# Two attention layers on one core: score matmuls spread over each slot by estimated tensor time

### Which function is being tuned?

```python
x = x + _layernorm(_L0_attn_ref(_layernorm(x), Wq, bq, Wk, bk, Wv, bv, Wo, bo))   # causal
x = x + _layernorm(_L0_ffn_ref(_layernorm(x), g_info, W_qkv, W_proj, b_proj))     # two classes

# _L0_attn_ref
scores = jnp.einsum('bhqd,bhkd->bhqk', q, k) / jnp.sqrt(jnp.float32(HEAD_DIM))
scores = jnp.where(mask, scores, jnp.float32(NEG))
out = jnp.einsum('bhqk,bhkd->bhqd', jax.nn.softmax(scores, axis=-1), v)
return out.transpose(0, 2, 1, 3).reshape(batch, seq, D_MODEL) @ Wo.T + bo

# _L0_ffn_ref
pos = sim > 0.9        # sim: mean cosine of the heads' queries to g_info, scaled to 0..1
x_pos, x_neg = masked_attn(pos), masked_attn(~pos)
reg_out = (x_pos[:, :REG] + x_neg[:, :REG]) * 0.5
tok_out = jnp.where(pos[:, :, None, None], x_pos[:, REG:], x_neg[:, REG:])
```

### Which lines change?

In each slot all work other than S, the small steps included, is now put into one list in its old order. The scores S are laid between its members at equal distances of estimated tensor time: with n scores, number k (from 0) stands ahead of the first member whose middle lies at or beyond k/n of the slot's estimated total, and what is left comes at the end. Before, S alternated with ST and PV by count alone, and the small steps came behind them.

```diff
+PE_WORK = {"mT": 0.4, "OT": 0.7, "oT": 0.7, "xT": 0.7, "y": 1.0, "q": 0.9, "k": 0.9, "sx": 0.9, "n_eT": 0.3, "n_o": 0.3,
+           "n_sum": 0.2}
+
+
+def pe_work(step, causal):
+
+    queries = S - 128 * step.kb if causal else S
+    if step.kind == "ST":
+        return 0.22 * queries * len(exp_uses(causal, step.kb)[step.use][0]) / 512
+    if step.kind == "PV":
+        return 0.95 * queries / 512
+    return 1.0 + step.two if step.kind == "tok" else PE_WORK.get(step.kind, 0.0)
+
+
+def spread(maxima, others, causal):
+
+    steps, left, spent = [], list(maxima), 0.0
+    total = sum(pe_work(o, causal) for o in others)
+    for o in others:
+        work = pe_work(o, causal)
+        while left and (len(maxima) - len(left)) * total <= (spent + work / 2) * len(maxima):
+            steps.append(left.pop(0))
+        steps.append(o)
+        spent += work
+    return steps + left
...
             maxima = [] if last and m + 2 >= STEPS else [Step("S", m + 2, use=n) for n in MAXIMA_AT[causal][kb]]
-            placed = [(n / len(maxima), 0, n) for n in range(len(maxima))] + [((n + 0.5) / len(others), 1, n)
-                                                                             for n in range(len(others))]
-            steps += [(maxima, others)[which][n] for _, which, n in sorted(placed)]
-            steps += load[1:2]
+            others += load[1:2]
             if kb == 1 and not (last and m + 1 == STEPS):
-                steps.append(Step("mT", m + 1))
+                others.append(Step("mT", m + 1))
             if kb == 2 and (m > 0 or not first):
-                steps.append(Step("OT", m - 1))
+                others.append(Step("OT", m - 1))
...
-            steps += work_of(POST_EVEN, 0, True, slot) + (work_of(PREP2_EVEN, 0, True, slot) if causal else [])
+            others += work_of(POST_EVEN, 0, True, slot) + (work_of(PREP2_EVEN, 0, True, slot) if causal else [])
+            steps += spread(maxima, others, causal)
```

More of the change, by code:

```diff
@@ L165, in turn_steps @@
             maxima = [] if last and m + 2 >= STEPS else [Step("S", m + 2, use=n) for n in MAXIMA_AT[causal][kb]]
-            placed = [(n / len(maxima), 0, n) for n in range(len(maxima))] + [((n + 0.5) / len(others), 1, n)
-                                                                             for n in range(len(others))]
-            steps += [(maxima, others)[which][n] for _, which, n in sorted(placed)]
-            steps += load[1:2]
+            others += load[1:2]
             if kb == 1 and not (last and m + 1 == STEPS):
-                steps.append(Step("mT", m + 1))
+                others.append(Step("mT", m + 1))
             if kb == 2 and (m > 0 or not first):
-                steps.append(Step("OT", m - 1))
+                others.append(Step("OT", m - 1))
             if causal and not first:
-                steps += work_of(PREP2_EVEN, -2, True, slot + SLOTS)
+                others += work_of(PREP2_EVEN, -2, True, slot + SLOTS)
             if causal and not last:
-                steps += work_of(PREP1_EVEN, 2, False, slot)
+                others += work_of(PREP1_EVEN, 2, False, slot)
             if not first:
-                steps += work_of(POST_ODD, -1, True, slot) + (work_of(PREP2_ODD, -1, True, slot) if causal else [])
+                others += work_of(POST_ODD, -1, True, slot) + (work_of(PREP2_ODD, -1, True, slot) if causal else [])
             if causal and not last:
-                steps += work_of(PREP1_ODD, 3, False, slot)
+                others += work_of(PREP1_ODD, 3, False, slot)
             if not causal:
-                steps += work_of(NEG_EVEN, 0, True, slot) + work_of(NEG_ODD, 1, True, slot)
-            steps += work_of(POST_EVEN, 0, True, slot) + (work_of(PREP2_EVEN, 0, True, slot) if causal else [])
+                others += work_of(NEG_EVEN, 0, True, slot) + work_of(NEG_ODD, 1, True, slot)
+            others += work_of(POST_EVEN, 0, True, slot) + (work_of(PREP2_EVEN, 0, True, slot) if causal else [])
+            steps += spread(maxima, others, causal)
     return steps
```

### Where does the old version spend its time?

One profiled execution on the slowest core, in us unless ns is written; L12 is line 12 of the kernel. 1 busy time (PEld: TensorE's weight loads), 2 busy tenths in 40 slices (PEclk: granted clock), 3 DMA queues, 4 the chain that ended last, 5 costly groups with the idle time before them and its releaser, 6 DMA issues. The chain is left out here.

```text
span 1004.5 us, 20601 instructions
## 1 busy us (share of the span) xinstructions
PE 844.3 (84%) x5765; PEld 369.9 (37%) x5765; DVE 738.1 (73%) x1630; ACT 608.1 (61%) x1161; POOL 320.4 (32%) x623
## 2 busy tenths in 40 slices
PE   2079999888888898898823699999999999999994
PEld 1034554444444454454320133333333333333331
DVE  3175877786958787777165788898989798989852
ACT  1136776566656666666520177777777777777783
POOL 3243545454544554535341101121212121212020
PEclk9578999899999999999865599999999999999998
DMA  4422412325242242402145002011020202030000
GB/s 125 120 71 71 121 34 72 94 60 128 65 109 59 57 118 57 118 13 55 26 109 129 2 2 53 20 39 44 15 69 12 70 11 69 11 70 12 3 12 10
DMA packets 53015, 58.68 MB, mean 58 GB/s; under 512 B 8672, under 2 KB 43312, under 8 KB 52912
## 3 DMA queue, kind: packets, MB, share of 16 engines
q1 hardware_dynamic: 51952, 56.68, 22.3%
q10 hardware_dynamic: 960, 0.79, 0.2%
HBM read 29.35 MB, written 27.30 MB: 56 GB/s over the span
## 5 line engine op out<-in xcount | busy, mean ns | idle before, releaser
L856 DVE TENSOR_REDUCE nm<-work 128x1 f32<-128x512 f32 (+3 forms) x864 | 518.8, 660 | 95.7 <-PE work L615 58.8
L761 ACT ACTIVATE E<-st 128x512 f32<-128x512 f32 (+1 forms) x864 | 448.5, 589 | 160.5 <-PE st L634 148.1
L611 PE MATMUL work<-kk,qpad 98*128 98x512 bf16 (+3 forms) x1024 | 341.0, 355 | 39.5 <-DMA kk<-k_scr 15.4
L634 PE MATMUL st<-qpad,kk 101*128 101x512 bf16 (+3 forms) x1024 | 298.0, 347 | 26.8 <-ACT E L761 14.4
L652 PE MATMUL pv<-E,vpad 128*32 128x512 f32 (+3 forms) x2048 | 235.7, 533 | 10.3 <-POOL E L1016 7.4
L611 PEld LDWEIGHTS work<-kk,qpad 98*128 98x128 bf16 x1024 | 101.2, 99 | 179.0 <-DVE nm L856 88.3
L634 PEld LDWEIGHTS st<-qpad,kk 101*128 101x128 bf16 x1024 | 92.0, 99 | 136.7 <-ACT E L761 68.9
L1016 POOL TENSOR_SCALAR_AFFINE_SELECT E<-E 128x512 f32<-128x512 f32 x128 | 81.7, 639 | 159.4 <-ACT E L761 159.0
L615 PE MATMUL work<-tri_sb,id 128*128 128x128 bf16 x512 | 99.4, 224 | 0.0
L1027 POOL CAST nms<-nm 128x16 bf16<-128x16 f32 x64 | 13.0, 203 | 253.0 <-DVE nm L856 253.0
L775 ACT COPY mT<-work 12x512 bf16<-12x512 bf16 x64 | 36.7, 574 | 71.3 <-PE work L623 71.3
(11 more groups left out here) (115 smaller groups left out, 685.9 us busy)
## 6 DMA issues: line engine op xcount, KB each, us to landing
q_scr<-parts SPq DMA_DIRECT2D x192, 64.0 KB, 2.0
k_scr<-parts SPq DMA_DIRECT2D x192, 64.0 KB, 2.0
qpad<-q_scr SPq DMA_DIRECT2D x64, 192.0 KB, 4.8
kk<-k_scr SPq DMA_DIRECT2D x32, 384.0 KB, 6.5
x_all<-x SPq DMA_DIRECT2D x8, 256.0 KB, 5.5
out<-x_all SPq DMA_DIRECT2D x8, 256.0 KB, 2.3
qpad<-mT ACTq DMA_DIRECT2D x64, 12.0 KB
pen<-m_scr SPq DMA_DIRECT2D x8, 80.0 KB, 4.2
```

The source lines that it names most:

```text
L611: mm = nc.tensor.matmul(o, qpad[0:MAX_ROW, par, c, h, i * 128:(i + 1) * 128], kk[0:MAX_ROW, par, p * S:p * S + keys], start=True, stop=not ...
L634: mm = nc.tensor.matmul(bank[:, a * queries:(a + 1) * queries], kk[0:ROWS, par, p * S + kb * 128:p * S + (kb + 1) * 128], qpad[0:ROWS, par ...
L761: nc.scalar.activation(E[:, kb, heads[0]:heads[-1] + 1, 0:queries], src, ACT.Exp, scale=SCALE).then_inc(g["exp_done"], 1)
L856: nc.vector.tensor_reduce(nm[:, m % 2, i, heads[0]:heads[-1] + 1], src, AX.X, ALU.max, negate=True).then_inc(g["max_done"], 1)
```

### How fast was the old version?

| What | us |
| --- | --- |
| Median of 3 runs | 1012.75 (1006.53 to 1015.58) |
| Profiled execution, its own time | 1006.19 |
| Span of the profile | 1004.5 |
| PE busy | 844.3 (84%) |
| PE weight loads busy | 369.9 (37%) |
| DVE busy | 738.1 (73%) |
| ACT busy | 608.1 (61%) |
| POOL busy | 320.4 (32%) |

### What was predicted before the run?

The prediction took TensorE to bound the second (non-causal) phase, so a new stall in its queue costs its full length unless it replaces another. Its terms, 17 + 6 - 11 = +12 us, gave 1025 us, range 1000 to 1045.

### Did it help?

The kernel now needs 4.5% more time.

The changed kernel takes 1050.86 us (median of 4 runs, 1048.31 to 1051.66) where the kernel before takes 1014.16 us (4 runs, 1006.53 to 1016.33): a ratio of 1.0448, 95% interval 1.0393 to 1.0503. It is 4.5% slower, with the same instructions.

What follows compares the result with a forecast made beforehand.

Steps and rivals of the forecast that it cites:

- the discount in the non-causal phase: Non-causal slots: 0.22 us wait before the fourth transposed score, at most 28 us over 128 slots; three fifths taken, 17 us.
- the causal phase at 6 us: Causal phase: the same bunching hits the 64 slots with four transposed scores, at 0.1 us each, 6 us.
- 11 us given back by VectorE: Score matmuls no longer in one burst: banks held by VectorE cost less, 11 us given back.

### Why the prediction had the direction right and the size wrong

**The measured outcome.** The change made the kernel slower by 4.5% (1014.16 to 1050.86 us), and the main cause is the fourth transposed-score matmul of each slot. Transposed scores have three PSUM banks, so the fourth takes the bank of the first and waits until ScalarE has read it for the exponential: 1.07 us after the first one starts, made of 0.42 us until the exponential starts, its 0.60 us, and 0.05 us to the next weight load. Before, two score matmuls stood between the first and the fourth, five matmuls of 0.22 us in all, and the bank came free just in time. Counting tensor time evenly over the slot left one of them or none in nearly every slot, and TensorE, which takes its matmuls in order, stood for about 0.2 us where one was left. With two score matmuls put between the first and the fourth again, and the small work left where the change put it, the kernel took 1011.48 us beside 1004.98 for the kernel before on the same chip: all but 6.5 us of the loss gone. With the fourth moved back behind a second score matmul instead, and everything else where the change put it, it took 1000.13 us beside 1005.35: the whole loss gone. With one score matmul less between them in the old order, small work untouched, it took 1032.91 us beside 1004.98.

**The mechanism was right.** The prediction named this wait, and 0.22 us for a slot with one score matmul left. A slot of the changed kernel's trace shows the fourth's start at 732.59 us where its turn came at 732.39. So the direction was not luck; the sizes of all three terms of the sum (+17, +6, -11 us) were off. In what follows, a matmul's delay is how far it starts beyond the shortest usual distance from the start of the one ahead.

**First step that failed: the discount in the non-causal phase.** The bound was 128 slots times 0.22, 28 us, and the prediction took three fifths of it, 17 us, since VectorE already delayed part of the slots. That phase lost 29.8 us; the fourth transposed score alone was delayed by 25.7 us more (7.2 to 32.9). The slots that waited for VectorE hid little of the stall. The profile before had a sign of it: TensorE was at its limit in the phase, with matmuls in flight for 119.62 of 120 us. The other 4 us of the 29.8 are not this stall: with two score matmuls between the first and the fourth again, the phase still took 416.4 us beside 412.2.

**Second step: the causal phase at 6 us.** It lost 13.9 us. All four transposed scores stood together in many slots, so the fourth waited longer than in the other phase: in the slots with four it was delayed by 32.7 us in all, against 16.9. The prediction priced these 64 slots at 0.1 us each, lower than the slots of the other phase, though it had seen that the bunching was denser here.

**Third step: 11 us given back by VectorE.** The prediction expected evenly spaced score matmuls to wait less for VectorE to free their banks. They did not: by their starts they were delayed by 26 us in both kernels, and their weight loads waited longer for the maxima (88.3 to 115.3 us). The small products other than mT (the transposes of the row maxima) were delayed by about 10 us less, but the new neighbours in the queue have longer shortest distances, by about 14 us in all. With the stall mostly removed by two score matmuls between, the rest of the change cost 6.5 us (1011.48 beside 1004.98) in place of giving 11 back. The score matmuls' waits were the wrong thing to price: when the fourth transposed score was moved back, those of the weight loads stayed (113.7 us) and the kernel became 0.5% faster than the one before. Most of such a wait lies under earlier matmuls: the score matmuls themselves waited only 11.2 us for the maxima in that kernel.

**What is not settled.** With four banks for the transposed scores and three for the rest, the changed order cost 1.8 us in the non-causal phase but still 14.5 us in the causal one. Longer waits of the transposed scores for the row of maxima (11.7 to 23.7 us) and later score matmuls (by 6 us) go with it there; that these are its cause was not tried. Nor was it tried how much of the gain in the causal phase with the fourth moved back (421.2 to 407.9 us) comes from the even spacing, and how much from a fourth transposed score that waits even less than before the change. The clock can have a part in it too: in the causal phase the granted clock was 0.96 before, 0.95 with the change and 0.98 with the fourth moved back, that is 30, 40 and 14 us at the lower of its two levels (1.2 GHz). Whether that is chance or follows from the order of the matmuls is open. The fourth's own extra delay does not come from it: counted at full clock alone, it is 15.8 us before and 30.5 us with the change in that phase.

**On reading the busy shares.** The Trainium skill, Perfetto Trace Analysis, Identifying the Most-Contended Engine, says that the busy share of matmuls is not a good measure of how close a kernel is to its peak, since they are pipelined, and names the weight loads' share in its place, beside the rate of arithmetic. This trace agrees: matmul busy time rose from 844.3 to 872.2 us while the kernel became slower, and the weight loads' share fell from 37% to 35%. That section has pipelined instructions look smaller than they are; in this profile they look larger, 0.38 us for a matmul whose successor starts after 0.22 us.

### What carries over to other kernels?

Where matmuls rotate through n banks, look for the distance in the queue between one matmul and the nth after it: the work between them has to last as long as the reader's whole round (start, read, release), here 1.07 us. A placement that balances tensor time over a slot but ignores that distance can turn a just-in-time release into a stall in nearly every slot; here, in the phase that TensorE bounds, it was paid almost in full (25.7 of the 28 us that 128 slots of 0.22 us make). Price such a stall by the starts of the matmuls, since the list of waits shows only a part of it (14.4 of 38 us here), and don't set against it a wait that lies under work still in flight.
